# Cross-attention and feed-forward block: PSUM banks shared out anew between score tiles and maximum tiles

## The chip, the cores and the metric

The kernel runs on one core of a Trainium2 chip. The metric is the device time of one execution in microseconds (us); a measurement is the median of several runs.

## The reference

32 batches, each with 56 queries and a context of 1500 rows of 128 features, 16 heads of 8 features, everything in float32:

```python
q = heads(layernorm(x) @ Wq + bq)
k, v = heads(ctx @ Wk + bk), heads(ctx @ Wv + bv)
x = x + merge(softmax(q k^T / sqrt(8)) @ v) @ Wo + bo
h = relu(layernorm(x) @ W1[1] + b1[1])       # the gates pick expert 1
x = x + h @ W2[1] + b2[1]
```

## The kernel before, in words

Every engine runs its own hand-written program, and semaphores tie the programs together. Work goes batch by batch. `steps` runs one `step` for each batch number b, the middle ones in a loop of two batches. One step of TensorE (PE) holds work of three batches at once: the scores and the products with the probabilities of batch b, the maxima and the V projection of batch b+1, and the transposed context and the K projection of batch b+2. Ahead of the first scores, two steps do only the work of the batches to come; `step` for b = -1 holds the 24 maxima of batch 0 and no scores.

The softmax needs the largest score of each query and head before the exponent is taken. PE finds it with extra matmuls: `score_max` (L459 to L469) multiplies two heads' queries (112 columns) with 500 keys into one PSUM bank, and VectorE (DVE) reduces that bank to one maximum for each of the 112 rows in `reduce_max` (L841 to L844). There are 8 pairs of heads and 3 stretches of 500 keys, so 24 maxima, n = 0 to 23, for each batch. Maximum n lies in bank `X_BANK[n % len(X_BANK)]`. From n = `len(X_BANK)` on, PE waits at L466 until the reduction that last read that bank is done. When all 24 are reduced, `split_shift` (L846) makes the negated maximum of each row, PE turns it with `shift_rows` (L471) into bank `X_BANK[0]`, and DVE (L883, three pieces) and ScalarE (ACT, L710, one piece) copy it from there into `q_pack`, as rows that the scores of the next step multiply with ones.

The scores themselves are `score` (L479 to L501): two matmuls of 224 columns fill bank `banks[n % len(banks)]`, 24 times for a batch, and ACT takes the exponent out of that bank into `probs` (L665). Before matmul n, PE waits at L488 to L496 until the exponent has left the bank. `attend` (L503) then multiplies 8 x 2 blocks of probabilities with V into `O_BANK`.

The order on PE is written out. A step has four slots of six scores; `MX_PLACES` and `MX_COUNTS` (L84 to L86) say in which place of which slot how many maxima stand between the scores. The first slot holds maxima 0 to 5, the second 6 to 12, the third 13 to 19 and the last 20 to 23; most stand singly between two scores (about 0.45 us apart), and maxima 6 and 7, 13 and 14, and 20 to 22 stand close ahead of the three `attend` of their slot, so that the next maximum comes later by the length of these. K projections (L443, L444, L446) come in slots 1 and 2, V projections (L455) in slots 2 and 3. The order on DVE is written out too: the reductions in order of n, with the three `store_k_lo` (L861) ahead of the reductions 11, 13 and 18 (`K_LO_AT`), each of which waits for ACT's `store_k_hi` (L688) of the same part of K; with `store_acc` (L822) at the start of a step, and with `invert_sums` (L827, L829) ahead of reduction 23. So a matmul that waits for a reduction waits for what stands before that reduction on DVE as well, and everything behind that matmul on PE waits too.

PSUM has eight banks. Beside those of the scores and the maxima there are `O_BANK` 5 for the products with V and `A_BANK`, `B_BANK` 6 and 7 for transposes, projections and sums. The feed-forward part after the last batch uses the banks of the scores and maxima again (`OUT_BANK`, `PROJ_BANK`, `HID_BANK`).

Of the kernel before, what the change touches and what calls it, by code (L numbers as in the profile page):

```python
# [42 lines left out]
def xattn_ffn_kernel(nc, x, ctx, Wk, bk, Wv, bv, Wq, bq, Wo, bo, W1, b1, W2, b2, out):  # L43
    B, SQ, D = x.shape
# [3 lines left out]
    KT = 12  # L48
    KP = SK // KT
    UT = 4  # L50
    UN = KT // UT
# [43 lines left out]
    with ExitStack() as es:  # L95
# [3 lines left out]
        def sem(name):  # L99
            return es.enter_context(nc.semaphore(name))  # L100
# [47 lines left out]
        bo_row, b2_row, attn_row = (sb(n, [1, D]) for n in ("bo_row", "b2_row", "attn_row"))  # L148
        rows_all = sb("rows_all", [128, 2, D])
        ps = es.enter_context(nc.psum_tensor("ps", [128, 8, 512], F32))  # L150
        S_BANK = (0, 1)
        X_BANK = (2, 3, 4)
        O_BANK = 5
        A_BANK, B_BANK = 6, 7
        T_UNIT, K_UNIT, V_UNIT = (A_BANK, B_BANK, A_BANK), (B_BANK, A_BANK, B_BANK), 3 * (A_BANK,)

        OUT_BANK = X_BANK[1:] + (A_BANK, B_BANK)
        PROJ_BANK = (X_BANK[1], X_BANK[2], X_BANK[1], B_BANK)
        HID_BANK = (S_BANK, (X_BANK[0], O_BANK))


        x_loaded, qk_loaded, w_loaded = sem("x_loaded"), sem("qk_loaded"), sem("w_loaded")
# [16 lines left out]
        v_projected, v_stored = sem("v_projected"), sem("v_stored")  # L179
# [3 lines left out]
        scored, exped, av_done = sem("scored"), sem("exped"), sem("av_done")  # L183
# [16 lines left out]
        def inside(b, d=0):  # L200

            return not isinstance(b.n, int) or 0 <= b.n + d < B

        def shift_copy(b1_, n):

            return (q_pack[3 * R:128, b1_.par, n // 2:G:2, PC * (n % 2):PC * (n % 2) + PC],
                    ps[R * n:R * n + R, X_BANK[0], 0:2 * PC].rearrange("p (h c) -> p h c", h=2))

        def score_banks(b):

            return S_BANK if inside(b, 1) else S_BANK + (X_BANK[0], A_BANK)

        def steps(eng, step, last=2, in_first=lambda: None, after_first=lambda: None):

# [154 lines left out]
        def _(pe):  # L369
# [18 lines left out]
            def rest():  # L388
# [3 lines left out]

                mm(ps[0:1, X_BANK[-1], 0:D], bv_sb[:], wo_sb[:], start=True, stop=True).then_inc(attn_row_made, 1)
                pe.wait_ge(attn_row_stored, 1)
# [7 lines left out]
            def project_rows(n, bank):  # L402

                lo, hi = TB[n]
                pe.wait_ge(attn_stored, -(-128 * hi // SQ))
                if n == 2:
                    pe.wait_ge(x1_stored, 1)
                for t in range(lo, hi):
                    last = mm(ps[:, bank, D * (t - lo):D * (t - lo) + D], attn_flat[:, 128 * t:128 * t + 128], wo_sb[:],
                              start=True, stop=True)  # L410
                last.then_inc(o_projected, 1)
# [67 lines left out]
            def score(b, n):  # L479
                t, half = n // 2, n % 2  # L480
                banks = score_banks(b)
                if n == 0:
                    for stored, pieces in zip(shift_stored, SHIFT_PIECES):
                        pe.wait_ge(stored, len(pieces) * (b.n + 1))
                    pe.wait_ge(q_copied, b.n + 1)
                    if not inside(b, -1):
                        pe.wait_ge(k_ones_made, 2)
                if inside(b, 1) and (inside(b, -1) or n >= 2):  # L488
                    pe.wait_ge(exped, 2 * KT * b.n + n - 1)
                elif not inside(b, 1):  # L490
                    if n < 2:
                        pe.wait_ge(exped, 2 * KT * b.n + n - 1)
                    elif n == 3:
                        pe.wait_ge(v_stored, UN * B)
                    elif n >= len(banks):
                        pe.wait_ge(exped, 2 * KT * b.n + n - len(banks) + 1)  # L496
                for g in range(2):
                    last = mm(ps[0:KP, banks[n % len(banks)], GC * g:GC * g + GC],  # L498
                              k_pack[:, b.par, 2 * half + g, KP * t:KP * t + KP],
                              q_pack[:, b.par, 2 * half + g], start=True, stop=True)  # L500
                last.then_inc(scored, 1)  # L501
# [32 lines left out]
            def step(b, in_first=lambda: None):  # L534
# [19 lines left out]
                for slot in range(SLOTS):  # L554
                    for n in range(SU):
                        if n == (2 if inside(b, 1) else 4):
                            maxima(slot, "sums")
                            if slot == LAST and inside(b, -1):
                                if inside(b, 2):
                                    pe.wait_ge(k_lo_stored, UN * (b2_.n + 1))  # L560
                                turn_sums(bm)
                            maxima(slot, "attend")

                            for t in range(ST):
                                if slot == 0 and inside(b, -1):
                                    attend(bm, KT - ST + t)
                                elif slot and inside(b):
                                    attend(b, ST * (slot - 1) + t)
                        if n == 4:
                            maxima(slot, "early")  # L570
                            products(slot, EARLY)
                            if slot in O_AT and inside(b) and not inside(b, 1):
                                project_rows(O_AT[slot], PROJ_BANK[O_AT[slot]])
                        if n in MX_PLACES:
                            maxima(slot, n)
                        if slot == LAST and n == 5 and inside(b, 1):
                            shift_rows(b1_)
                        if inside(b):
                            score(b, SU * slot + n)
# [13 lines left out]
            def transpose_rows(n):  # L593
                lo, hi = TB[n]
                pe.wait_ge(rows_normed, TT + hi)
                for t in range(lo, hi):
                    last = nc.tensor.transpose(ps[:, OUT_BANK[n], 128 * (t - lo):128 * (t - lo) + 128], xn[:, t],
                                               ident[:])
                last.then_inc(xn_transposed, 1)

            def project_hid(n):
                lo, hi = TB[n]
                pe.wait_ge(xnt_stored, len(TB) + n + 1)
                if n == 0:
                    pe.wait_ge(exped, 2 * KT * B)
                    pe.wait_ge(acc_stored, B)
                if n >= 2:
                    pe.wait_ge(hid_stored, 2 * n - 2)
                for h in range(2):
                    mm(ps[:, HID_BANK[n % 2][h], 0:128 * (hi - lo)], w1_sb[:, 128 * h:128 * h + 128],  # L610
                       xn_t[:, 128 * lo:128 * hi], start=True, stop=True).then_inc(hid_projected, 1)

            def project_out(n):
                lo, hi = TB[n]
                pe.wait_ge(hid_stored, 2 * n + 2)
                for t in range(lo, hi):
                    for h in range(2):
                        last = mm(ps[:, OUT_BANK[n], D * (t - lo):D * (t - lo) + D],  # L618
                                  hid[:, n % 2, h, 128 * (t - lo):128 * (t - lo) + 128], w2_sb[:, h],
# [9 lines left out]
            transpose_rows(2)  # L629
            project_rows(late, PROJ_BANK[late])  # L630
            project_hid(1)
# [8 lines left out]
        def _(act):  # L640
# [19 lines left out]
            def exponent(b, n):  # L660
                t, half = n // 2, n % 2
                act.wait_ge(scored, 2 * KT * b.n + n + 1)
                if inside(b, -1) or t >= RING:
                    act.wait_ge(av_done, KT * b.n + t - RING + 1)
                nc.scalar.activation(probs[0:KP, 2 * (t % RING) + half], ps[0:KP, score_banks(b)[n % len(score_banks(b))], 0:HALF], ACT.Exp,  # L665
                                     scale=SCALE).then_inc(exped, 1)
# [68 lines left out]
            def store_rows_t(n):  # L735
                lo, hi = TB[n]
                act.wait_ge(xn_transposed, len(TB) + n + 1)
                copy(xn_t[:, 128 * lo:128 * hi], ps[:, OUT_BANK[n], 0:128 * (hi - lo)]).then_inc(xnt_stored, 1)

            def store_hid(n):  # L740
# [5 lines left out]
                for h in range(2):  # L746
                    act.wait_ge(hid_projected, 2 * n + h + 1)
                    nc.scalar.activation(hid[:, n % 2, h, 0:128 * (hi - lo)], ps[:, HID_BANK[n % 2][h], 0:128 * (hi - lo)],
                                         ACT.Relu, bias=b1_sb[:, h:h + 1]).then_inc(hid_stored, 1)
# [15 lines left out]
        def _(dve):  # L765
# [130 lines left out]
            def add_attention(n):  # L896
                lo, hi = TB[n]
                dve.wait_ge(row_added, 1)
                dve.wait_ge(o_projected, n + 1)
                vec.tensor_tensor(x_flat[:, D * lo:D * hi], ps[:, PROJ_BANK[n], 0:D * (hi - lo)], x_flat[:, D * lo:D * hi],  # L900
                                  ALU.add).then_inc(x1_stored, 1)
# [29 lines left out]
            for n, (lo, hi) in enumerate(TB):  # L931
                dve.wait_ge(y_projected, n + 1)
                vec.tensor_tensor(y_flat[:, D * lo:D * hi], ps[:, OUT_BANK[n], 0:D * (hi - lo)], x_flat[:, D * lo:D * hi],
                                  ALU.add).then_inc(y_stored, 1)
# [23 lines left out]
```

## Time and profile before

| | us |
|---|---|
| median of 3 runs (827.2 to 828.79) | 827.49 |
| the profiled execution | 831.67 |
| its span, first to last instruction | 829.9 |
| PE busy with matmuls | 804.4 |
| DVE busy | 679.4 |
| ACT busy | 549.1 |
| GpSimd (POOL) busy | 435.6 |

The mean granted clock of TensorE over the span was 0.988. Times in the rows further down are counted from the first instruction of the profiled execution. A row of a group gives busy time, mean duration of one instruction and idle time before it; a row of the waits says which engine, for which line's instruction, waited for which other one. In the chain of waits each piece has its start and its length, and one piece ends where the next begins.

### The profile page before, as it was taken

What the parts mean: (1) busy time and instruction counts of PE and PEld (TensorE: products, weight loads), DVE (VectorE), ACT (ScalarE), POOL (GpSimd) and SP (SyncE); (2) the same over time, 40 slices, a digit from 0 to 9 for tenths busy, and PEclk for the clock granted to TensorE, in tenths of its full rate; (3) what the DMA queues carried; (4) which work ended last, traced back from release to release, by engine and by line L of the source; (5) the groups of instructions that cost most, each with busy time, mean ns of one, the idle gap of its engine ahead of it and who ended that gap; (6) DMA issues with size and microseconds to landing.
All of it is one profiled execution on the core that took longest, in us unless ns stands there. A gap on an engine that the chain in (4) does not pass through costs nothing.

```text
span 829.9 us, 29922 instructions
## 1 busy us (share of the span) xinstructions
PE 804.4 (97%) x10221; PEld 682.5 (82%) x10221; DVE 679.4 (82%) x1322; ACT 549.1 (66%) x1116; POOL 435.6 (52%) x692
## 2 busy tenths in 40 slices
PE   4789999999999999999999999999999999999997
PEld 2468888888888888888888888888888888888875
DVE  5678888888888888888888888888888888888865
ACT  3347666767676667767676767676767676766673
POOL 7755555654456566545565655455566544565000
PEclk9789999999999999999999999999999999999999
DMA  7565665556555655665665556656655565555201
GB/s 162 148 164 119 154 152 145 135 140 156 133 148 133 163 132 133 151 157 129 149 149 140 135 133 142 154 143 149 149 136 131 145 156 132 149 131 127 49 3 44
DMA packets 59487, 112.11 MB, mean 135 GB/s; under 512 B 20258, under 2 KB 43172, under 8 KB 59460
## 3 DMA queue, kind: packets, MB, share of 16 engines
q1 hardware_dynamic: 47172, 100.72, 50.1%
q0 software_dynamic: 12288, 11.03, 5.4%
q8 instruction: 16, 0.26, 0.2%
q14 instruction: 11, 0.09, 0.0%
HBM read 26.02 MB, written 0.92 MB: 32 GB/s over the span
## 4 chain that ended last, share of the span: by engine, by line
PE 95%; DVE 3%; DMA 1%; ACT 1%; issue 0%; SPq 0%; ACTq 0%
PE ps L467 25%; PE ps L498 21%; PE ps L513 20%; PE ps L455 10%; PE ps L428 5%; PE ps L443 3%; PE ps L444 3%; PE ps L446 2%; PE ps L474 1%; DVE mx L843 1%; PE ps L522 1%; PE ps L610 1%; PE ps L618 1%; DMA ctx_rows<-in_ctx_dram 1%; PE ps L530 1%; PE ps L385 1%
## 5 line engine op out<-in xcount | busy, mean ns | idle before, releaser
L843 DVE TENSOR_REDUCE mx<-ps 112x1 f32<-112x500 f32 x768 | 474.7, 670 | 42.3 <-PE ps L467 37.1
L665 ACT ACTIVATE probs<-ps 125x448 f32<-125x448 f32 x768 | 378.2, 551 | 198.1 <-PE ps L498 196.6
L467 PE MATMUL ps<-k_pack,q_mx 96*112 96x500 f32 x768 | 323.6, 424 | 2.7 <-DVE mx L843 1.9
L498 PEld LDWEIGHTS ps<-q_pack,k_pack 128*125 128x125 f32 x1536 | 262.1, 188 | 35.8 <-issue 6.2
L498 PE MATMUL ps<-q_pack,k_pack 128*125 128x224 f32 x1536 | 289.3, 278 | 1.6 <-DVE q_pack L883 0.4
L356 POOL DMA_DIRECT2D q_mx<-q_diag x384 | 189.7, 502 | 7.0 <-issue 6.3
L513 PE MATMUL ps<-probs,v_ext 125*32 125x112 f32 (+1 forms) x6144 | 173.7, 261 | 0.0
L467 PEld LDWEIGHTS ps<-k_pack,q_mx 96*112 96x112 f32 x768 | 136.0, 178 | 39.4 <-DVE mx L843 17.8
L513 PEld LDWEIGHTS ps<-probs,v_ext 125*32 125x32 f32 (+1 forms) x6144 | 141.3, 104 | 26.4 <-issue 15.0
L332 POOL CAST q_pack<-q_mx 96x896 fp32r<-96x896 f32 x32 | 29.7, 929 | 209.1 <-PE ps L498 203.7
L320 POOL TENSOR_TENSOR c_lo<-ctx_t,c_hi 128x500 fp32r<-128x500 f32 x93 | 117.0, 1258 | 17.1 <-POOL c_hi L317 16.9
L317 POOL CAST c_hi<-ctx_t 128x500 fp32r<-128x500 f32 x93 | 55.8, 600 | 94.8 <-ACT ctx_t L680 84.3
L455 PE MATMUL ps<-wv_sb,ctx_t 128*125 128x128 f32 x768 | 101.2, 275 | 0.0
L455 PEld LDWEIGHTS ps<-wv_sb,ctx_t 128*125 128x125 f32 x768 | 92.5, 189 | 0.3
L688 ACT ACTIVATE k_hi<-ps,bk_sb 128x500 fp32r<-128x500 f32 x96 | 65.5, 682 | 27.8 <-PE ps L446 26.3
L861 DVE SCALAR_TENSOR_TENSOR k_lo<-ps,bk_sb,k_hi 128x500 fp32r<-128x500 f32 x96 | 70.5, 734 | 15.4 <-ACT k_hi L688 13.5
L674 ACT COPY v_ext<-ps 125x512 f32<-125x512 f32 x96 | 56.3, 587 | 12.9 <-PE ps L455 11.4
L680 ACT COPY ctx_t<-ps 128x500 f32<-128x500 f32 x96 | 53.3, 588 | 15.0 <-PE ps L428 11.3
L428 PE MATMUL ps<-ident,ctx_rows 125*128 125x125 f32 x384 | 53.9, 278 | 4.7 <-DMA ctx_rows<-in_ctx_dram 4.7
L883 DVE CAST q_pack<-ps 32x224 fp32r<-32x224 f32 x96 | 37.1, 387 | 18.8 <-PE ps L474 16.7
L428 PEld LDWEIGHTS ps<-ident,ctx_rows 125*128 125x128 f32 x384 | 45.6, 145 | 8.3 <-issue 5.7
L822 DVE COPY acc_sb<-ps 128x224 f32<-128x224 f32 x32 | 12.5, 392 | 35.7 <-PE ps L513 35.7
(86 smaller groups left out, 472.6 us busy)
## 6 DMA issues: line engine op xcount, KB each, us to landing
k_pack<-k_hi SPq DMA_DIRECT2D x256, 125.0 KB, 2.4
ctx_rows<-in_ctx_dram SPq DMA_DIRECT2D x32, 672.0 KB
k_pack<-k_lo SPq DMA_DIRECT2D x128, 125.0 KB, 2.4
k_pack<-k_hi SPq DMA_DIRECT2D x256, 62.5 KB, 2.0
q_mx<-q_diag POOLq DMA_DIRECT2D x384, 28.0 KB, 1.7
k_pack<-k_lo SPq DMA_DIRECT2D x128, 62.5 KB, 2.0
ctx_rows<-in_ctx_dram SPq DMA_DIRECT2D x32, 78.0 KB
x_sb<-in_x_dram SPq DMA_DIRECT2D x1, 896.0 KB, 5.7
```

The source lines that it names most:

```text
L320: nc.gpsimd.tensor_tensor(c_lo[:, cols], ctx_t[:, b2_.par, cols], c_hi[:, cols].bitcast(F32), ALU.subtract).then_inc(c_lo_made, 1)
L356: pool.dma_start(q_mx[R * term:R * term + R, b2_.par, g].bitcast(F32), q_diag[R * g:R * g + R, part].rearrange("p i q -> p (i q)").bitcast ...
L428: last = nc.tensor.transpose(ps[:, bank, KP * s:KP * s + KP], ctx_rows[:, b2_.par, UT * u + s], ident[0:KP, 0:KP])
L455: last = mm(ps[0:KP, V_UNIT[u], D * s:D * s + D], ctx_t[:, b1_.par, KP * t:KP * t + KP], wv_sb[:], start=True, stop=True)
L467: mm(ps[0:PC, X_BANK[n % len(X_BANK)], 0:UC], q_mx[:, b1_.par, p // 2, PC * (p % 2):PC * (p % 2) + PC], k_pack[0:3 * R, b1_.par, p // 2, U ...
L498: last = mm(ps[0:KP, banks[n % len(banks)], GC * g:GC * g + GC], k_pack[:, b.par, 2 * half + g, KP * t:KP * t + KP], q_pack[:, b.par, 2 * ...
L513: last = mm(ps[R * j:R * j + hi - lo, O_BANK, PC * i:PC * i + PC], v_ext[:, b.par, t, j, lo:hi], probs[0:KP, 2 * (t % RING) + j // 2, GC * ...
L665: nc.scalar.activation(probs[0:KP, 2 * (t % RING) + half], ps[0:KP, score_banks(b)[n % len(score_banks(b))], 0:HALF], ACT.Exp, scale=SCALE ...
L674: copy(dst, src).then_inc(v_stored, 1)
L688: nc.scalar.activation(k_hi[:, UC * u:UC * u + UC], ps[:, K_UNIT[u], 0:UC], ACT.Identity, bias=bk_sb[:]).then_inc(k_hi_stored, 1)
L843: vec.tensor_reduce(mx[:, n % PAIRS, n // PAIRS:n // PAIRS + 1], ps[0:PC, X_BANK[n % len(X_BANK)], 0:UC], AX.X, ALU.max).then_inc(max_redu ...
L861: vec.scalar_tensor_tensor(k_lo[:, cols], ps[:, K_UNIT[u], 0:UC], bk_sb[:], k_hi[:, cols].bitcast(F32), ALU.add, ALU.subtract).then_inc(k_ ...
```

## The change

Bank 2 goes from the maxima to the scores. Scores then rotate over banks 0, 1, 2, and maxima over 3 and 4. The waits of `score` are written anew to fit: a score waits for the exponent three scores back, no longer two, and in the last batch four back as before. The condition at L465 and L466 is written with `len(X_BANK)`, so its text stays and its meaning moves: maximum n waits for reduction n-2, no longer n-3. The banks of the feed-forward part keep their numbers (3, 4, 6, 7 for the output, 0, 1 and 2, 5 for the hidden layer); `shift_rows` moves from bank 2 to bank 3.

```diff
         ps = es.enter_context(nc.psum_tensor("ps", [128, 8, 512], F32))
-        S_BANK = (0, 1)
-        X_BANK = (2, 3, 4)
+        S_BANK = (0, 1, 2)
+        X_BANK = (3, 4)
         O_BANK = 5
         A_BANK, B_BANK = 6, 7
         T_UNIT, K_UNIT, V_UNIT = (A_BANK, B_BANK, A_BANK), (B_BANK, A_BANK, B_BANK), 3 * (A_BANK,)
 
-        OUT_BANK = X_BANK[1:] + (A_BANK, B_BANK)
-        PROJ_BANK = (X_BANK[1], X_BANK[2], X_BANK[1], B_BANK)
-        HID_BANK = (S_BANK, (X_BANK[0], O_BANK))
+        OUT_BANK = X_BANK + (A_BANK, B_BANK)
+        PROJ_BANK = (X_BANK[0], X_BANK[1], X_BANK[0], B_BANK)
+        HID_BANK = (S_BANK[:2], (S_BANK[2], O_BANK))
...
         def score_banks(b):
 
-            return S_BANK if inside(b, 1) else S_BANK + (X_BANK[0], A_BANK)
+            return S_BANK if inside(b, 1) else S_BANK + (A_BANK,)
...
-                if inside(b, 1) and (inside(b, -1) or n >= 2):
-                    pe.wait_ge(exped, 2 * KT * b.n + n - 1)
-                elif not inside(b, 1):
-                    if n < 2:
-                        pe.wait_ge(exped, 2 * KT * b.n + n - 1)
-                    elif n == 3:
-                        pe.wait_ge(v_stored, UN * B)
-                    elif n >= len(banks):
-                        pe.wait_ge(exped, 2 * KT * b.n + n - len(banks) + 1)
+                if n < 3:
+                    if inside(b, -1):
+                        pe.wait_ge(exped, 2 * KT * b.n + n - 2)
+                elif n == 3 and not inside(b, 1):
+                    pe.wait_ge(v_stored, UN * B)
+                else:
+                    pe.wait_ge(exped, 2 * KT * b.n + n - len(banks) + 1)
```

## Rows read from the trace of the kernel before

**Rows 1.** The page: busy time of each engine, share of the span, instructions.
```profile
PE 804.4 (97%) x10221; PEld 682.5 (82%) x10221; DVE 679.4 (82%) x1322; ACT 549.1 (66%) x1116; POOL 435.6 (52%) x692
```
**Rows 2.** Busy time by stretch: start:end, length, engines, granted clock, DMA share, GB/s.
```profile
31.00:52.00 21.00, 17.11 (x64) 12.21 (x63) 17.70 (x31) 4.93 (x8) 14.58 (x24) 0.76 0.57 145
52.00:100.00 48.00, 47.24 (x588) 40.41 (x588) 38.89 (x73) 33.66 (x69) 25.10 (x40) 1.00 0.58 140
100.00:400.00 300.00, 299.53 (x3970) 258.22 (x3974) 252.85 (x475) 209.06 (x429) 169.33 (x267) 1.00 0.59 143
```
**Rows 3.** The waits from 100 to 400 us: total us, times, longest.
```profile
ACT probs L665 <- PE ps L498: 77.0, 50, 1.9
...
DVE mx L843 <- PE ps L467: 13.7, 26, 0.7
...
PEld ps L467 <- DVE mx L843: 5.7, 32, 0.2
...
PEld ps L498 <- ACT probs L665: 1.3, 7, 0.3
```
**Rows 4.** The waits over the whole span, scores alone.
```profile
PEld ps L498 <- ACT probs L665: 3.9, 20, 0.5
```
**Rows 5.** Groups of instructions in one batch, 408.83 to 432.67 us.
```profile
L843 DVE TENSOR_REDUCE mx<-ps 112x1 f32<-112x500 f32 x24 | 14.9, 670 | 1.2 <-PE ps L467 1.1
L665 ACT ACTIVATE probs<-ps 125x448 f32<-125x448 f32 x24 | 11.8, 551 | 6.2 <-PE ps L498 6.2
```
**Rows 6.** The chain of waits in that batch: maxima 0, 2, 5, 7, then one L443.
```profile
412.63 0.41 PE ps L467
...
413.71 0.23 PE ps L467
...
416.11 0.24 PE ps L467
...
417.01 0.23 PE ps L467
...
419.60 0.24 PE ps L443
```
**Rows 7.** The same chain: maxima 13 to 15, 17, and 20 to 23.
```profile
422.30 0.23 PE ps L467
...
422.74 0.37 PE ps L467
...
424.40 0.41 PE ps L467
...
425.47 0.23 PE ps L467
...
428.37 0.23 PE ps L467
...
428.81 0.23 PE ps L467
...
429.26 0.31 PE ps L467
...
430.86 0.41 PE ps L467
```
**Rows 8.** DVE's timeline in that batch: start, length, instruction, count, idle before.
```profile
421.25 0.74 DVE L861 SCALAR_TENSOR_TENSOR k_lo<-ps,bk_sb,k_hi 128x500 fp32r<-128x500 f32 x1
421.91 1.25 DVE L843 TENSOR_REDUCE mx<-ps 112x1 f32<-112x500 f32 x2
...
427.13 0.74 DVE L861 SCALAR_TENSOR_TENSOR k_lo<-ps,bk_sb,k_hi 128x500 fp32r<-128x500 f32 x1 [0.40 <-ACT k_hi L688]
427.79 3.01 DVE L843 TENSOR_REDUCE mx<-ps 112x1 f32<-112x500 f32 x5
...
431.31 0.68 DVE L843 TENSOR_REDUCE mx<-ps 112x1 f32<-112x500 f32 x1
```
**Rows 9.** PE's timeline in the step without scores, where the clock was below full.
```profile
42.93 1.25 PE L467 MATMUL ps<-k_pack,q_mx 96*112 96x500 f32 x2 [0.85 <-DVE mx L843]
43.98 0.62 PE L443 MATMUL ps<-c_hi,wk_lo 128*128 128x500 f32 x1
44.39 0.62 PE L444 MATMUL ps<-c_hi,wk_hi 128*128 128x500 f32 x1
```
**Rows 10.** The chain of waits, the end of each batch's maxima: first and second `shift_rows`.
```profile
408.96 0.31 PE ps L474 x2
...
432.79 0.31 PE ps L474 x2
```

## The prediction

> **What bounds the kernel now.** I read the busy times first. PE has matmuls in flight for 97% of the span, DVE is busy for 82% of it [rows 1]. A busy PE need not be at its peak, so the table by stretch comes next: from 100 to 400 us PE shows 299.53 of 300 us at full clock [rows 2]. PE issues without a pause there, so whatever holds one of its matmuls back is added to the time, unless PE waits less elsewhere.
>
> The waits then say on whom PE is kept waiting. In those 300 us its weight loads stood 5.7 us for reductions of the maxima and 1.3 us for exponents; ACT, on the other side, stood 77.0 us for scores, while DVE stood for maxima only 13.7 us [rows 3]. So ACT empties score banks faster than PE fills them, and DVE keeps up with the maxima only just. The groups of one batch give the sizes: a reduction takes 0.67 us, and 24 of them 14.9; an exponent takes 0.55, and ACT is idle for 6.2 us before its 24 [rows 5]. A batch lasts 432.79 - 408.96 = 23.83 us [rows 10].
>
> **The change, the score side.** It removes the wait for the exponent two scores back and puts in one for three back. Over the whole span the weight loads of scores waited 3.9 us for exponents, 20 times [rows 4], and in the steady part PE still had matmuls in flight nearly all that time [rows 2, 3]. The gain lies between 0 and 3.9 us; I take 0, since ACT idles for scores and a PE that is late elsewhere never meets a late exponent.
>
> The Trainium skill (Perfetto Trace Analysis, section Matmuls) asks that independent groups of matmuls rotate through different PSUM banks, so that emptying one overlaps the matmuls of the next. By that rule a third bank for the scores would overlap more, and the sum would be at most 3.9 us lower; the rows show that two banks overlap already.
>
> Banks of the feed-forward part are the same numbers as before, `shift_rows` only moves to another bank behind the same waits, and the last batch has four score banks in either kernel. No instruction is added or dropped and no DMA moves: these edits cost 0, and need no cover.
>
> **The change, the maximum side.** Maximum n waits for reduction n-2 where it waited for n-3. First, the price of one such wait. Maximum 14 shows one now: reduction 11 starts at 421.91 and ends 0.67 later, at 422.58 [rows 8]; the matmul of maximum 14 ends at 422.74 + 0.37 = 423.11 [rows 7], 0.53 later. Maximum 22 shows the same: reduction 19, the second of the run that begins at 427.79, ends at 429.04 [rows 8], the matmul at 429.26 + 0.31 = 429.57 [rows 7]. So **a waiting maximum's matmul ends 0.53 us after the reduction that frees its bank.** That is more than the 0.23 us that a maximum takes in the chain when nothing holds it [rows 7], because its weights are loaded only then.
>
> A reduction starts 0.04 us after its matmul ends where DVE is free (maximum 23 ends at 431.27 [rows 7], its reduction starts at 431.31 [rows 8]); in a run, reductions start (3.01 - 0.67) / 4 = 0.585 us apart [rows 8]. With two banks, therefore, the matmuls of maxima n-2 and n end at least 0.04 + 0.67 + 0.53 = 1.24 us apart, even with DVE free. Now I compare that with the distances of today, and carry the delay D along:
>
> - Maximum 0 ends at 413.04, maximum 2 at 413.94 [rows 6]: 0.90 apart, so 0.34 is added. D = 0.34.
> - Maximum 5 ends at 416.35, maximum 7 at 417.24 [rows 6]: 0.89 apart, 0.35 added. D = 0.69. Then `attend` gives DVE time to catch up.
> - Maximum 13 needs reduction 11, which stands on DVE behind the first `k_lo`. That one starts at 421.25, as soon as ACT has stored its K, and reduction 11 follows 0.66 later, at 421.91 [rows 8]. All of this comes D later: reduction 11 starts at 422.60 and ends at 423.27, so the matmul ends at 423.80. Without the wait it would end at 422.53 + 0.69 = 423.22 [rows 7]. 0.58 added, D = 1.27. Reduction 12 then ends at 423.86, maximum 14 may end at 424.39, and with D alone it ends at 424.38: nothing added.
> - Maximum 15 ends at 424.81, maximum 17 at 425.70 [rows 7]: 0.35 added, D = 1.62.
> - Maximum 20 needs reduction 18, which stands behind the third `k_lo`, and that one waits for ACT, which waits for PE: 427.13 + D = 428.75, reduction 18 from 429.41 to 430.08 [rows 8]. The matmul may end at 430.61, against 428.60 + 1.62 = 430.22 [rows 7]. 0.39 added, D = 2.01. Reduction 19 ends 0.585 later, maximum 21 at 431.20 against 429.04 + 2.01 = 431.05: 0.15, D = 2.16. Reduction 20 waits for its matmul and ends at 430.61 + 0.71 = 431.32, maximum 22 at 431.85 against 429.57 + 2.16 = 431.73: 0.12, D = 2.28.
> - Maximum 23 comes behind `attend`, and reduction 21 is long done. What follows it, from the negated maxima to the first score, hangs on reduction 23 as before and moves by D.
>
> So **a batch becomes 2.28 us longer**, 26.1 in place of 23.83. Queued behind each waiting matmul on PE are scores, projections and `attend`, hence ACT's exponents and DMAs for later batches: all come D later, and none has to be waited for anew, as ACT has 6.2 us to spare [rows 5].
>
> Thirty-one batches find their maxima so. Those of batch 0 are found in a step without scores, in which DVE is busy 17.70 of 21.00 us and PE already stands up to 0.85 us for it [rows 2, 9]; DVE sets that pace, so a bank less could cost nothing there, or, if each of the 22 maxima from the third on laid its 0.23 us [rows 7] bare, 5 us. I take 2.3, as in the others. The sum is 32 x 2.28 = 73 us. The profiled execution took 831.67 us, 4.2 more than the median of the runs, so I add to the median: 827.5 + 73 = **900 us**.
>
> **Bounds.** The unknown is what a wait costs when it falls elsewhere than the two of today. If the weights were loaded beside other work, the matmul would end 0.14 earlier (0.37 against 0.23 [rows 7]) at the five maxima that wait on their own account, 2, 7, 13, 17 and 20; the two behind 20 keep their distance. That is 0.70 less: 827.5 + 32 x 1.58 = 878. At the other end two more maxima a batch that stand as near to a wait as 14 does (0.01 us) would each pay those 0.14, 32 x 0.28 = 9 us, and the step without scores 5 us in place of 2.3: 912.
>
> **The rivals.**
>
> 1. *DVE's queue does not matter.* If the `k_lo` came out of the way (ACT earlier, PE later), only the distances count: maxima 2, 7, 17 and 22 (0.97 behind maximum 20) give 0.34 + 0.35 + 0.35 + 0.27 = 1.31 us a batch, 827.5 + 42 = 869. Against it: the third `k_lo` stood 0.40 us for ACT [rows 8], and ACT for PE, so it moves with PE.
> 2. *The clock falls.* In the step without scores, with gaps of 0.85 us ahead of PE's maxima, L444 starts 0.41 us behind L443 [rows 9], where an L443 in the steady part takes 0.24 [rows 6]; the granted clock of that stretch is 0.76 [rows 2], a mixture of the levels 2.4 and 1.2 GHz. If the new gaps brought the lower level everywhere, a batch would last 23.83 x 0.41 / 0.24 = 40.7 us, and the kernel 827.5 + 32 x 16.9 = 1368; in half the time, 1098. Against it: the gaps worked out above are at most 0.58 us long, with dense work between them, and from 52 to 100 us, where PE's matmuls left 0.76 us open, the clock is 1.00 [rows 2]. The Trainium skill (TensorE: Matmul & The Clock Gate, section What's actually happening) says that the slow state is the default and that activity releases it; the 0.76 agrees with that, and by it every new gap speaks against this change.
> 3. *Faster.* The maxima's waits stay hidden, and the third score bank takes away the 3.9 us of rows 4: 823.6 us. This happens if reduction n-2 ends 0.53 us ahead of the end of every matmul n. Against it: maximum 0 ends at 413.04, its reduction can't end before 413.75, and maximum 2 ends 0.19 later [rows 6]. If the gain and hidden waits cancel, nothing changes; the rows leave as little room for that.
>
> **How the numbers follow.** The forecast, 900 with 878 to 912, has 0.86; the first rival 0.08, the second 0.03, faster 0.02, no change 0.01. From no change a measurement can tell about 0.2%, 1.7 us. The range is that of the forecast; it leaves out the rivals, 14 in 100 and its own tails. Slower: 0.86 + 0.08 + 0.03 = 0.97.
>
> **What would show it.** In the changed profile, waits of L467's weight loads for DVE's L843 of 1.5 to 2.5 us a batch, in seven or eight places, in place of 5.7 us in 300; reductions 0 to 2 no longer in one run; distances of 1.24 us between maxima 0 and 2, 5 and 7, 15 and 17; a batch of 26.1 us between two `shift_rows`; a clock of 1.00; score loads without waits for ACT. Wrong would be a batch under 25.4 (the wait is cheaper, or DVE's queue is no hindrance) or matmuls at the lower clock (rival 2).

## The result, and the profile of the changed kernel

The changed kernel takes 906.01 us (median of 4 runs, 902.24 to 907.63) against 827.68 (median of 4): 1.0938 times as long, with a 95% interval of 1.0902 to 1.0974. The forecast was 900, with a range of 878 to 912. Its profiled execution took 906.38 us, with a span of 904.6. Lines behind L494 stand two lower than before: L496 is the score (L498 before), L511 `attend` (L513), L663 the exponent (L665), L686 `k_hi` (L688), L841 the reduction (L843), L859 `k_lo` (L861).

The busy times of the page and, below them, one row of the table by stretch (start:end, length, engines, granted clock, DMA share, GB/s):

```profile
PE 854.6 (94%) x10221; PEld 698.8 (77%) x10221; DVE 697.8 (77%) x1322; ACT 555.3 (61%) x1116; POOL 434.6 (48%) x692
```

```profile
31.00:52.00 21.00, 18.70 (x53) 12.03 (x53) 16.28 (x26) 4.25 (x7) 14.53 (x24) 0.59 0.54 138
52.00:100.00 48.00, 45.12 (x516) 37.36 (x514) 36.37 (x65) 31.07 (x63) 24.57 (x39) 1.00 0.51 125
100.00:400.00 300.00, 290.32 (x3622) 241.23 (x3621) 236.69 (x437) 191.94 (x390) 148.22 (x235) 1.00 0.54 131
```

The counts are the same, and every engine has a smaller share: the same work is spread over more time. That PE's busy time is 50 us larger than before is no more work, but matmuls drawn longer: a maximum that waits takes 0.48 us in the chain below, one that does not 0.23. So PE's matmuls are in flight for 290.32 of 300 us where it was 299.53 [rows 2], at full clock as before, but the loss is larger than these 9 us: in the 300 us there are 3622 matmuls instead of 3970. The waits of the same 300 us (total, times, longest) name the cause:

```profile
ACT probs L663 <- PE ps L496: 87.0, 57, 2.5
...
DVE mx L841 <- PE ps L467: 29.8, 57, 1.0
PEld ps L467 <- DVE mx L841: 21.7, 67, 0.8
...
DVE k_lo L859 <- ACT k_hi L686: 8.2, 12, 0.7
...
PE ps L467 <- DVE mx L841: 4.8, 13, 0.6
```

Weight loads of maxima wait 21.7 us for reductions, in place of 5.7 [rows 3], and DVE waits longer for maxima too (29.8 in place of 13.7): with two banks, PE and DVE take turns at waiting for each other. No wait of a score load for an exponent is left in these 300 us; over the whole span there are four, 0.7 us, instead of 20 with 3.9 us [rows 4].

The chain of waits shows where in a batch. This is the one from `shift_rows` at 445.59 on, start and length of each piece:

```profile
445.59 0.31 PE ps L474 x2
...
449.27 0.42 PE ps L467
449.70 0.02 issue
449.72 0.69 DVE mx L841
450.41 0.04 issue
450.45 0.48 PE ps L467
...
453.11 0.23 PE ps L467
...
454.11 0.48 PE ps L467
...
457.87 0.69 ACT k_hi L686
...
458.58 0.05 DVE k_lo L859
...
459.24 0.68 DVE mx L841
...
459.96 0.48 PE ps L467
```

Maximum 0 ends at 449.70, its reduction runs from 449.72 to 450.41, and only then does maximum 2 begin; it ends at 450.45 + 0.48 = 450.93, 1.24 us behind maximum 0 (0.90 in rows 6). Maximum 5 ends at 453.34 and maximum 7 at 454.59, 1.25 apart. For maximum 13 the chain leaves PE and runs through ACT and DVE before it comes back: ACT stores K, DVE makes the `k_lo`, DVE reduces maximum 11, PE goes on. The same chain, later in the batch, and the next `shift_rows`:

```profile
462.76 0.69 DVE mx L841
463.45 0.04 issue
463.50 0.48 PE ps L467
...
466.78 0.48 PE ps L467
...
467.48 0.37 PE ps L467
...
468.07 0.44 PE ps L467
```

```profile
471.73 0.31 PE ps L474 x2
```

This batch lasts 471.73 - 445.59 = 26.14 us.

### The profile page after: what moved, and what is told of

The parts are those of the page before. It is cut to its first block, busy times and chain, and to the rows that moved or that the text cites. A ratio compares the mean times of both kernels' runs of the same rounds, so it can differ in the third digit from the quotient of the medians.

```text
span 904.6 us, 29964 instructions
## 1 busy us (share of the span) xinstructions
PE 854.6 (94%) x10221; PEld 698.8 (77%) x10221; DVE 697.8 (77%) x1322; ACT 555.3 (61%) x1116; POOL 434.6 (48%) x692
## 4 chain that ended last, share of the span: by engine, by line
PE 74%; DVE 13%; issue 6%; ACT 5%; DMA 1%; DVEq 0%; SPq 0%; ACTq 0%
PE ps L467 22%; PE ps L511 18%; PE ps L496 12%; DVE mx L841 11%; PE ps L455 6%; PE ps L428 5%; ACT k_hi L686 4%; PE ps L446 2%; PE ps L443 2%; PE ps L444 2%; PE ps L474 1%; PE ps L608 1%; PE ps L520 1%; DVE k_lo L859 1%; PE ps L616 1%
## 5 line engine op out<-in xcount | busy, mean ns | idle before, releaser
L841 DVE TENSOR_REDUCE mx<-ps 112x1 f32<-112x500 f32 x768 | 491.5, 674 | 89.9 <-PE ps L467 87.6
L663 ACT ACTIVATE probs<-ps 125x448 f32<-125x448 f32 x768 | 384.7, 550 | 242.3 <-PE ps L496 240.4
L467 PE MATMUL ps<-k_pack,q_mx 96*112 96x500 f32 x768 | 345.2, 451 | 28.4 <-DVE mx L841 15.3
L496 PEld LDWEIGHTS ps<-q_pack,k_pack 128*125 128x125 f32 x1536 | 266.0, 188 | 35.7 <-issue 6.2
L496 PE MATMUL ps<-q_pack,k_pack 128*125 128x224 f32 x1536 | 288.5, 277 | 1.4 <-DVE q_pack L881 0.4
L467 PEld LDWEIGHTS ps<-k_pack,q_mx 96*112 96x112 f32 x768 | 135.8, 177 | 101.1 <-DVE mx L841 62.3
L511 PE MATMUL ps<-probs,v_ext 125*32 125x112 f32 (+1 forms) x6144 | 173.7, 261 | 0.0
L511 PEld LDWEIGHTS ps<-probs,v_ext 125*32 125x32 f32 (+1 forms) x6144 | 141.3, 104 | 26.1 <-issue 14.7
L686 ACT ACTIVATE k_hi<-ps,bk_sb 128x500 fp32r<-128x500 f32 x96 | 65.4, 681 | 42.4 <-PE ps L446 40.3
L859 DVE SCALAR_TENSOR_TENSOR k_lo<-ps,bk_sb,k_hi 128x500 fp32r<-128x500 f32 x96 | 70.6, 736 | 25.4 <-ACT k_hi L686 23.5
```

What stands on the lines that cost most here:

```text
L467: mm(ps[0:PC, X_BANK[n % len(X_BANK)], 0:UC], q_mx[:, b1_.par, p // 2, PC * (p % 2):PC * (p % 2) + PC], k_pack[0:3 * R, b1_.par, p // 2, U ...
L511: last = mm(ps[R * j:R * j + hi - lo, O_BANK, PC * i:PC * i + PC], v_ext[:, b.par, t, j, lo:hi], probs[0:KP, 2 * (t % RING) + j // 2, GC * ...
L686: nc.scalar.activation(k_hi[:, UC * u:UC * u + UC], ps[:, K_UNIT[u], 0:UC], ACT.Identity, bias=bk_sb[:]).then_inc(k_hi_stored, 1)
L841: vec.tensor_reduce(mx[:, n % PAIRS, n // PAIRS:n // PAIRS + 1], ps[0:PC, X_BANK[n % len(X_BANK)], 0:UC], AX.X, ALU.max).then_inc(max_redu ...
L859: vec.scalar_tensor_tensor(k_lo[:, cols], ps[:, K_UNIT[u], 0:UC], bk_sb[:], k_hi[:, cols].bitcast(F32), ALU.add, ALU.subtract).then_inc(k_ ...
```

## The experiments

Durations are medians. Each kernel was timed against the kernel before on the same chip, and the ratio has its 95% interval.

**Two banks each, one idle.** Is it the maxima's bank alone? Scores keep banks 0 and 1 and their old waits, maxima have 3 and 4.

```diff
-        X_BANK = (2, 3, 4)
+        X_BANK = (3, 4)
...
-            return S_BANK if inside(b, 1) else S_BANK + (X_BANK[0], A_BANK)
+            return S_BANK if inside(b, 1) else S_BANK + (2, A_BANK)
```

> Two banks for the scores as before, two for the maxima as after; bank 2 stands empty but for the last batch. If the whole loss comes from the maxima and the third score bank is worth nothing, the time is that of the changed kernel, 906 us (within 3), and the batch 26.2 us. If the third score bank was worth the 3.9 us for which score loads waited before, it is 910 or more. If the three score banks themselves cost something, it is below 903.

Measured 905.77 us, ratio 1.0927 (1.0898 to 1.0955). The batches last 26.15 and 26.27 us in turn, and those of the changed kernel 26.14 and 26.29. The third score bank does take waits away (over the whole span score loads wait 14 times, 2.7 us, for exponents here, and four times, 0.7 us, in the changed kernel), but no time that shows: the two medians lie 0.24 us apart, within runs that spread over some 3 us. So the loss is on the side of the maxima.

**Shorter reductions.** Does the loss go with the time that a bank is held? This kernel leaves out half of the keys from every maximum (it reduces 250 of 500 columns).

```diff
-                vec.tensor_reduce(mx[...], ps[0:PC, X_BANK[n % len(X_BANK)], 0:UC], AX.X,
+                vec.tensor_reduce(mx[...], ps[0:PC, X_BANK[n % len(X_BANK)], 0:UC // 2], AX.X,
```

> The changed kernel, in which each reduction reads 250 of the 500 columns of its bank, so half of the maxima are left out; the matmuls are all there. A reduction should take about 0.41 us in place of 0.67. If the time comes from the turn-around of a bank, the distance of maxima n-2 and n shrinks from 1.24 to 0.98 us and DVE's queue with it: 0.3 to 0.5 us a batch over the kernel before, 836 to 845 us. If the loss had another cause (the clock, the score banks, the wait instructions themselves), the time stays above 890.

Measured 840.64 us, ratio 1.0152 (1.0128 to 1.0176). The group of the reductions and the chain at maxima 0 and 2:

```profile
L841 DVE TENSOR_REDUCE mx<-ps 112x1 f32<-112x250 f32 x768 | 310.9, 415 | 181.7 <-PE ps L467 161.5
```

```profile
415.08 0.41 PE ps L467
...
416.15 0.33 PE ps L467
```

A reduction takes 0.415 us, and maximum 2 ends at 416.48, 0.99 behind maximum 0: 0.04 + 0.415 + 0.53, as the turn-around of a bank asks. With PE's work and its waits in the program the same, 65 of the 78 us are gone. Shorter reductions empty DVE's queue sooner as well, so this run does not tell the turn-around of a bank and DVE's queue apart; the next two do.

**DVE's order, all three `k_lo`.** This splits the loss into distances and DVE's queue.

```diff
-    K_LO_AT = {(1, 5): 0, (2, 0): 1, (2, 5): 2}
+    K_LO_AT = {(2, 0): 0, (2, 1): 1, (LAST, 0): 2}
```

> The changed kernel with the three k_lo of DVE moved behind the reductions that PE waits for next: the first ahead of reduction 13 (was 11), the second ahead of 14 (was 13), the third ahead of 20 (was 18). If a good part of the loss is DVE's queue, the waits of maxima 13, 20 and 21 go and the distances stay: 0.35 at maxima 2, 7 and 17, 0.21 at 14, 0.27 at 22, that is 1.5 us a batch over the kernel before, about 878 us (874 to 884). If the place of the k_lo does not matter, 906 us.

Measured 881.32 us, ratio 1.0653 (1.0625 to 1.0681). A third of the loss was the queue. What stays is mostly the distances, at maxima 2, 7, 14, 17 and 22, but the chain shows one wait more than was reckoned, at maximum 16, which needs reduction 14, now behind the second `k_lo`. Against the kernel before it adds 0.29 us there and leaves 0.15 of the 0.35 at maximum 17, so 0.09 us a batch more, or 3 us: as much as the result lies above 878.

```profile
422.49 0.73 DVE k_lo L859
423.22 0.60 DVE mx L841
...
423.86 0.48 PE ps L467
```


**The third `k_lo` alone** (`(2, 5): 2` becomes `(LAST, 0): 2`, the first two stay):

> The changed kernel with only the third k_lo moved, ahead of reduction 20 (was 18). By the walk of the prediction the waits of maxima 20 and 21 (0.39 and 0.15) go and that of 22 grows from 0.12 to 0.27: 0.39 us a batch, 12 us, so 894. If the third k_lo held nobody back, 906; if it alone were the whole gain of moving all three, 881.

Measured 893.76 us, ratio 1.0785 (1.0758 to 1.0812). That is 12 us less than the changed kernel, as much as the walk gave the waits of maxima 20 and 21 less what maximum 22 gets back; the other 12 of the 25 us come when the first two `k_lo` are moved as well.

**The same move with three banks**, to see whether the kernel before can be had faster:

> The kernel before, with three maximum banks, and the same move of the three k_lo. By the theory the two waits that it has left go, 0.14 us at maximum 14 and 0.08 at maximum 22, 0.22 us a batch: 31 x 0.22 = 7 us less than 827.7, about 821. If they are only moved to another maximum, or the K packing or the V projection then comes late, 828 or more.

Measured 827.06 us, ratio 0.9997 (0.9981 to 1.0013): nothing. The chain shows why: maximum 14 takes 0.23 us, no longer 0.37 [rows 7], but maximum 17 takes 0.46.

```profile
417.90 0.23 PE ps L467
...
420.49 0.46 PE ps L467
```

Two `k_lo` between reductions 12 and 14 made reduction 14 late for maximum 17. The wait was moved, not removed.

**One `k_lo` less in that place:**

```diff
-    K_LO_AT = {(1, 5): 0, (2, 0): 1, (2, 5): 2}
+    K_LO_AT = {(1, 6): 0, (2, 0): 1, (LAST, 0): 2}
```

> The kernel before, three maximum banks, with the first k_lo ahead of reduction 12 (was 11), the second left ahead of 13, the third ahead of 20 (was 18). The earlier move took away the waits of maxima 14 and 22 but let maximum 17 wait 0.23 us for reduction 14, which two k_lo had pushed back. Here one k_lo is left between reductions 12 and 13, so maximum 17 should keep its 0.23 us without a wait: 0.22 us a batch less than before, 7 us, about 821. If PE's waits just move to another place once more, 827.

Measured 819.39 us, ratio 0.9888 (0.987 to 0.9906). **This version beats both kernels**, by 8 us and by 87. Its batches last 23.62 us, instead of 23.83 and 23.93 in turn before; 31 times that difference is 8 us. Maxima 14 and 17, and 20 to 22 ahead of the last `attend` of a batch, all take 0.23 us:

```profile
414.24 0.23 PE ps L467
...
416.82 0.23 PE ps L467
...
419.72 0.23 PE ps L467
...
420.16 0.23 PE ps L467
...
420.62 0.23 PE ps L467
```

**One bank for the scores, four for the maxima.** How much would the scores suffer?

```diff
-        S_BANK = (0, 1, 2)
-        X_BANK = (3, 4)
+        S_BANK = (0,)
+        X_BANK = (1, 2, 3, 4)
...
+                if inside(b, 1):
+                    if n or inside(b, -1):
+                        pe.wait_ge(exped, 2 * KT * b.n + n)
```

> The division the other way: one bank for the scores, four for the maxima, the last batch as before. Each score then waits for the exponent just before it: 0.04 + 0.55 us of exponent, 0.14 for a wake with late weights and 0.22 for two matmuls are about 0.95 us from score to score, where the rows show 0.45 in about half of the 24 places: some 6 us a batch more, about 1015 us. If the scores needed only one bank, it would be 827 or, without the two waits for reductions, 821.

Measured 1160.62 us (two runs), ratio 1.4018 (1.3976 to 1.4061): the direction as expected, the size not, 333 us more where 188 were expected. One distance in its chain (L499 is the score, L666 the exponent, ACTq ACT's sequencer, which works off waits):

```profile
503.12 0.23 PE ps L499 x2
503.37 0.04 ACTq L665
...
503.45 0.55 ACT probs L666
...
504.05 0.48 PE ps L499 x2
```

From score to score 504.53 - 503.35 = 1.18 us go by, not 0.95: the waiting score takes 0.48 for its two matmuls where 0.36 was counted, and ACT is 0.10 late instead of 0.04. The half of the 24 places that was counted would give 12 x (1.18 - 0.45) = 8.8 us a batch, and the batch grew by 10.5. In 300 us, 8.7 batches, weight loads of scores wait 130 times for exponents, 15 places a batch and not 12, which gives 11 us:

```profile
PEld ps L499 <- ACT probs L666: 103.0, 130, 1.3
```

**Order of ACT's waits.** The trace of the changed kernel showed a thing that I had not asked about: the first `k_hi` of a batch starts late, the third at once. PE's L446 and ACT's `k_hi` in one batch:

```profile
483.41 0.38 PE L446 MATMUL ps<-c_lo,wk_hi 128*128 128x500 f32 x1
...
490.56 0.39 PE L446 MATMUL ps<-c_lo,wk_hi 128*128 128x500 f32 x1
```

```profile
484.15 0.68 ACT L686 ACTIVATE k_hi<-ps,bk_sb 128x500 fp32r<-128x500 f32 x1 [0.40 <-PE ps L446]
...
490.98 0.68 ACT L686 ACTIVATE k_hi<-ps,bk_sb 128x500 fp32r<-128x500 f32 x1 [0.67 <-PE ps L446]
```

The first starts 0.36 us after its projection ends (483.79), the third 0.03 after its own (490.95). In the source both wait for the projection (L682) and then for four semaphores of the K packing (L685). The chain above leaves out what stands ahead of the first `k_hi` of that batch, whose projection ends at 457.64; for the third of the same batch, whose projection ends at 464.66, the instructions of L685 have a row of their own:

```profile
457.66 0.04 ACTq L685
...
457.73 0.02 ACTq L685
...
457.79 0.04 ACTq L685
```

```profile
L685 ACTq EVENT_SEMAPHORE  x2: 38/38/38, 463.4 to 463.5; - x2
```

So ACT works off three instructions of L685 after the first projection is done, and only then starts the `k_hi`, at 457.87. For the third, two such instructions are done by 463.5, 1.1 us before the projection ends.

```diff
+                if inside(b, 1) and u % 2 == 0:
+                    for g in range(G):
+                        act.wait_ge(k_packed[u // 2][g], 16 * PACKS * (b.n + 2))
                 act.wait_ge(k_projected, UN * b2_.n + u + 1)
-                if inside(b, 1) and u % 2 == 0:
-                    for g in range(G):
-                        act.wait_ge(k_packed[u // 2][g], 16 * PACKS * (b.n + 2))
```

> The changed kernel; in ACT's store_k_hi the four waits for the K packing, long fulfilled, stand ahead of the wait for the K projection and no longer behind it. In the changed kernel's trace the first k_hi of a batch starts 0.25 us after its projection ends in one batch and 0.35 in the next, the third 0.04. If these waits are worked off one by one after the projection, the first k_lo and reduction 11 come 0.21 to 0.31 us earlier, maximum 13 waits that much less: 0.26 us a batch, 8 us, about 898. If the waits cost nothing there, 906.

Measured 903.47 us, ratio 1.0898 (1.0864 to 1.0933); its interval overlaps that of the changed kernel (1.0902 to 1.0974), so the times alone don't settle it. Its batches last 26.11 and 26.14 us in turn, instead of 26.14 and 26.29. In its trace the first `k_hi` starts 0.12 us after L446 in all batches instead of 0.25 and 0.35 by turns, and the third 0.12 instead of 0.04: 0.18 won, 0.08 lost again, 0.1 us a batch or 3 us. I had not expected the third to lose.

The same edit in the kernel before:

> The kernel before with the same change of order. Reduction 11 comes 0.21 to 0.31 us earlier, so the wait of maximum 14 goes and with it most of the difference between one batch and the next (23.83 and 23.93 us): 0.1 to 0.2 us a batch, 3 to 6 us, about 823. If the order costs nothing, 827.5.

Measured 825.01 us, ratio 0.9966 (0.9946 to 0.9987), 3 us less. And on top of the best version:

> Three maximum banks, the k_lo of DVE ahead of reductions 12, 13 and 20, and the same change of order. PE has no wait for a reduction left in the middle of a batch, so an earlier k_lo has nothing to give: 819.4 as without it (within 2).

Measured 819.1 us, ratio 0.9877 (0.9852 to 0.9901), no difference from 819.39, as expected.

## Why the prediction held, point by point

**PE's row is the path.** It was dense before, and each wait came through to the end: 26.14 us a batch instead of 23.83, where 26.1 was forecast.

**The score side at 0.** Right within what the runs can tell, by the kernel with two banks each: fewer waits of scores for exponents, the same batch.

**The price of a wait, 0.53 us, and the distance of 1.24.** Right: 1.24 at maximum 2, 1.25 at maximum 7, and 462.74 to 463.98 at maximum 17 (maximum 15's reduction starts at 462.76). With a shorter reduction the distance is 0.99. The late weight load shows too: maximum 2's stands until the reduction is done and begins at 450.45, with its matmul:

```profile
450.45 0.17 PEld L467 LDWEIGHTS ps<-k_pack,q_mx 96*112 96x112 f32 x1 [0.30 <-DVE mx L841]
```

**The walk.** The delay D is the end of a maximum counted from the last `shift_rows` (445.59 here, 408.96 before), less the same of before, from the two chains:

| maximum | D forecast | D measured |
|---|---|---|
| 2 | 0.34 | 0.36 |
| 7 | 0.69 | 0.72 |
| 13 | 1.27 | 1.28 |
| 17 | 1.62 | 1.65 |
| 20 | 2.01 | 2.03 |
| 21 | 2.16 | 2.18 |
| 22 | 2.28 | 2.31 |

The small surplus begins at maximum 2, with 0.02, and stays about that. The batches in between measure 26.29 us from one `shift_rows` to the next, against 23.94 before, D = 2.35; the walk was made on one parity of the loop alone.

**The signs.** The waits of L467's weight loads come to 1.9 us a batch (21.7 in 11.5 batches), within the 1.5 to 2.5 of the forecast, in six places (67 times) rather than seven or eight; 13 more are on record as waits of the matmul itself. One sign did not come: reductions 0 to 2 still stand in one run on DVE, since reduction 1 fills the time until maximum 2 is there. In the kernel before, eight reductions follow each other from 413.08 on; here the run breaks off after reduction 2:

```profile
449.72 1.93 DVE L841 TENSOR_REDUCE mx<-ps 112x1 f32<-112x500 f32 x3
452.06 3.25 DVE L841 TENSOR_REDUCE mx<-ps 112x1 f32<-112x500 f32 x5 [0.40 <-PE ps L467]
```

**The step without scores.** This term was mis-sized. Its first `shift_rows` starts at 53.58 us instead of 51.84, which makes 1.7 us, where 2.3 were taken without a calculation. But the stretch from 31 to 52 us had a granted clock of 0.59 in this execution and of 0.76 in the one of before [rows 2], and that one was slow in this step. Three other kernels show how slow, and what the bank itself costs there. The kernel before with the three `k_lo` moved (profiled at 827.09 us, the usual time of the kernel before) had a clock of 0.92 there, the kernel before with the order of ACT's waits changed 1.00, and the changed kernel with the three `k_lo` moved 0.92. Their first `shift_rows`, in this order:

```profile
47.61 0.45 PE ps L474 x2
```

```profile
47.23 0.45 PE ps L474 x2
```

```profile
51.18 0.45 PE ps L474 x2
```

By the first two, this step loses some 6 us against a usual execution of before (an estimate: 53.58 less 47.61 or 47.23), more than the 5 us that the prediction gave it at most. The first and the third have the same order on DVE and the same clock there, and differ by the maximum bank: 51.18 - 47.61 = 3.6 us. The other 2.4 us, up to 53.58, go with the lower clock, 0.59 instead of 0.92, and with the other order on DVE, which no run tells apart there. So the second rival does appear in this step; whether the longer waits bring the clock down, no run shows.

**The sum.** The span grew by 904.6 - 829.9 = 74.7 us, 73 were forecast: 72.4 between the first and the last `shift_rows`, the 31 batches, 1.7 ahead of them and 0.6 behind. The medians grew by 78.3. The prediction took the 4.2 us between the profiled execution of before and the median for a mere offset, but they go with that execution's clock: executions of the kernel before with a mean clock of 0.988 to 0.990 took 831 to 832 us, those with 0.996 had a median of 827.8, and three of the four of the changed kernel had 0.987. So of the 6 us between 900 and 906 some 4 belong to the step without scores, and most of the rest to the batches (31 times 2.33 us where 2.28 was reckoned). The range covers this only by the 9 us that were set aside for two more waits a batch, which did not come; to that extent the range held by luck.

**The rivals.** That DVE's queue does not matter fell: with the three `k_lo` out of the way the kernel takes 881, not 906. The clock did not fall in the steady part (1.00 from 52 to 862 us), but in the step without scores it did. That the waits stay hidden fell at maximum 2 already.

## What to carry to other kernels

Count PSUM banks by turn-around, not by who seems busier: from the end of one matmul to the end of the next into the same bank run the reader's start, its work and the next matmul with its late weight load (here 0.04 + 0.67 + 0.53 us), and this time must fit into the distance at which the writer comes back to that bank. An in-order reader makes the bank's turn-around longer by whatever is queued ahead of the reduction that is waited for, so look first at what stands there; here moving two instructions on DVE won 1% in the kernel that had enough banks. When a wait vanishes, look in the chain for the place where it comes up next, before believing in the gain.

## What the runs showed of the hardware that was not expected

Semaphore waits can cost time even when what they wait for is long done, if they are worked off behind the one that releases. With the order of the kernel before, the first `k_hi` starts 0.25 us after the projection in one batch of the loop and 0.35 in the next (0.36 in the rows above), with the four waits ahead in the source 0.12 in both, and the batches' lengths, 23.83 and 23.93 us in turn before, came to 23.77 and 23.79. The same 0.25 and 0.35 stand in the kernel before, in the changed one and in the one with shorter reductions, whose batches differ by over 2 us; a late DMA of the K packing would not keep step with all three.

The order of the waits in the source is not the order in which they are worked off. The third `k_hi`, with the same five waits in the same order, starts after 0.04 us in the old order, since its L685 instructions were done before its projection ended, and after 0.12 in the new one, where an instruction of the projection's wait comes between the release and the `k_hi`. Why the first and the third are worked off in different orders stays open.
